# GpSimd adds eps to the variances of the mixing's norms, and the engines' orders within a round are new

**Profile.** How to read it: one execution, slowest core, us unless ns; L and a number is a source line. 1 busy time by engine, 2 the same in 40 slices (tenths; PEclk the granted TensorE clock), 3 DMA queues, 4 the chain that set the end, 5 groups by cost and what they waited for, 6 DMA issues and landing times. The chain is left out here.

```text
span 581.7 us, 10593 instructions; the slowest of 8 cores (568.1 to 581.7 us)
## 1 busy us (share of the span) xinstructions
PE 505.9 (87%) x3500; PEld 275.5 (47%) x3500; DVE 405.7 (70%) x1013; ACT 443.3 (76%) x756; POOL 168.9 (29%) x192
## 2 busy tenths in 40 slices
PE   3844999999999999999999998885889899896766
PEld 1622333333343333433334344443678788774545
DVE  2512566557878578785787668547999999987556
ACT  1442899999989999889998843953688889884554
POOL 9000222002221022210122103005657566655243
PEclk9957999999999999999999998996899999997888
DMA  7899889988988889878793155000000000000000
GB/s 190 215 126 218 218 167 172 159 142 170 179 172 155 123 169 202 181 143 138 105 148 53 19 139 165 2 1 0 1 1 2 1 2 1 2 1 1 1 2 18
DMA packets 22264, 56.76 MB, mean 98 GB/s; under 512 B 6209, under 2 KB 8642, under 8 KB 21954
## 3 DMA queue, kind: packets, MB, share of 16 engines
q1 hardware_dynamic: 22178, 56.03, 50.0%
q10 hardware_dynamic: 32, 0.07, 0.1%
HBM read 34.84 MB, written 17.04 MB: 89 GB/s over the span
## 5 line engine op out<-in xcount | busy, mean ns | idle before, releaser
L576 ACT ACTIVATE att_probs<-att_slot 128x1024 f32<-128x1024 f32 (+2 forms) x296 | 255.8, 986 | 21.0 <-PE att_slot L435 19.6
L473 PE MATMUL att_sums<-att_probs,att_v_strips 128*32 128x512 f32 (+3 forms) x1536 | 153.5, 498 | 0.0
L435 PE MATMUL att_slot<-att_q_rows,att_k_rows 49*128 49x512 f32 (+3 forms) x768 | 120.3, 400 | 18.4 <-DMA att_k_rows<-parts 8.2
L738 DVE SCALAR_TENSOR_TENSOR att_probs<-att_probs,att_causal 128x256 f32<-128x256 f32 x192 | 100.1, 559 | 32.1 <-ACT att_probs L576 31.9
L435 PEld LDWEIGHTS att_slot<-att_q_rows,att_k_rows 49*128 49x128 f32 x768 | 60.3, 190 | 130.9 <-ACT att_probs L576 82.1
L841 POOL TENSOR_TENSOR att_probs<-att_probs 128x1024 f32<-128x1024 f32 (+1 forms) x24 | 44.2, 1842 | 230.3 <-DVE att_probs L732 230.3
L473 PEld LDWEIGHTS att_sums<-att_probs,att_v_strips 128*32 128x32 f32 x1536 | 34.7, 109 | 49.7 <-issue 32.0
L646 DVE SCALAR_TENSOR_TENSOR att_lo<-att_slot,att_hi 128x1024 fp32r<-128x1024 f32 x16 | 19.6, 1224 | 37.5 <-ACT att_hi L561 37.5
L561 ACT ACTIVATE att_hi<-att_slot 128x1024 fp32r<-128x1024 f32 x16 | 16.4, 1024 | 30.8 <-PE att_slot L391 18.8
L732 DVE COPY att_probs<-att_slot 128x1024 f32<-128x1024 f32 (+1 forms) x24 | 22.9, 955 | 23.5 <-PE att_slot L435 23.5
L1460 PE MATMUL mix_ring<-mix_c_xk,mix_from_ck 128*128 128x256 f32 x112 | 27.9, 392 | 8.0 <-DVE mix_c_xk L1781 8.0
(11 more groups left out here) (253 smaller groups left out, 856.8 us busy)
## 6 DMA issues: line engine op xcount, KB each, us to landing
att_q_rows<-parts SPq DMA_DIRECT2D x96, 128.0 KB, 4.6
att_k_rows<-parts SPq DMA_DIRECT2D x96, 128.0 KB, 7.5
parts<-att_hi SPq DMA_DIRECT2D x16, 512.0 KB, 4.2
parts<-att_lo SPq DMA_DIRECT2D x16, 512.0 KB, 6.6
den<-in_xT SPq DMA_DIRECT2D x4, 512.0 KB, 8.6
rec_x_in_tok<-in_x SPq DMA_DIRECT2D x4, 512.0 KB, 6.7
num<-y_strips SPq DMA_DIRECT2D x63, 32.0 KB
den<-y_strips SPq DMA_DIRECT2D x63, 32.0 KB
```

The costliest lines, as they stand in the source:

```text
L435: mm = nc.tensor.matmul(slot[:, to:to + queries.stop - queries.start], k_rows[gi % 2][rows, h, keys], q_rows[gi % 2][rows, h, queries], st ...
L473: mm = nc.tensor.matmul(sums[STRIP * h:STRIP * h + STRIP, from_:to], v_strips[:, j, HPG * gi + h, :], probs[i % RING][:, h, from_ - lo_:to ...
L576: nc.scalar.activation(probs_of(m), scores_of(g, m), ACT.Square).then_inc(squared, 1)
L738: nc.vector.scalar_tensor_tensor(diag, diag, 1.0, causal[:, None, :].to_broadcast([P, n_heads_of(m), P]), ALU.add, ALU.mult).then_inc(prob ...
```

**Old kernel.**

| what | value |
|---|---|
| runs | 580.69, 583.47, 579.2 us; median 580.69 |
| the profiled execution | 583.54 us, span of the slowest core 581.7 us |
| spans of all cores | 568.1 to 581.7 us |
| busy in the span | PE 505.9, ACT 443.3, DVE 405.7, POOL 168.9 us |
| mixing's first norm (tm) adds of eps | 392.0 to 528.4 us |
| mixing's second norm (cm) adds of eps | 411.2 to 547.6 us |

**Reference program.**

```python
for l in range(4):
    h = layer_norm(x, ln1_w[l])                      # rsqrt(var + EPS): the norm "tm"
    prev = time_shift(h)
    k, v = mix(h, prev, tm_mix_k) @ Wk.T, mix(h, prev, tm_mix_v) @ Wv.T
    r = sigmoid(mix(h, prev, tm_mix_r) @ Wr.T)
    x = x + (r * wkv_scan(k, v, time_decay[l], time_first[l])) @ Wo.T
    h = layer_norm(x, ln2_w[l])                      # the norm "cm"
    prev = time_shift(h)
    kk = mix(h, prev, cm_mix_k) @ Wck.T
    vv = square(relu(kk)) @ Wcv.T
    rr = sigmoid(mix(h, prev, cm_mix_r) @ Wcr.T)
    x = x + rr * vv
x = layer_norm(x2 + layer_norm(x, lnf_w))            # the norms "fx" and "fs"
hidden = x @ W1 + b1
q = hidden + coefficient * sin(theta + 0.1 * hidden) # the phases of the feed-forward
x = layer_norm(x + relu(q) @ W2 + b2)                # the norm "fo"
```

**Modification.** The function `add_eps` and its two uses (tm, cm) go from VectorE; GpSimd's `rsqrt` gets the add ahead of its power, and waits for its own add's semaphore. The norms of the feed-forward (fx, fs, fo) keep VectorE's add. The order of the pieces within a slot is new on all four engines, with some lags: the output product from s - 3 to s - 2, the exponentials' arguments from the end of the slot s - 1 to the start of s - 2, tm's statistics and now its aggregate too at the end of slot s, the feed-forward one slot ahead, and the last pieces far behind so that they stand after all others.

```diff
 # VectorE
-            def add_eps(norm, r):
-                dve.wait_ge(norm["moments_done"], norms_to(norm, r))
-                after(dve, norm["rstd_done"], norms_to(norm, r - 2))
-                nc.vector.tensor_scalar(of(norm["var_eps"], r), norm["moments"][r % HELD][:, :, 1], EPS, None, ALU.add).then_inc(norm["var_done"], 1)
...
 # GpSimd
             def rsqrt(norm, r):
+                pool.wait_ge(norm["moments_done"], norms_to(norm, r))
+                after(pool, norm["xn_done"], norms_to(norm, r - 2))
+                nc.gpsimd.tensor_scalar(of(norm["var_eps"], r), norm["moments"][r % HELD][:, :, 1], EPS, None, ALU.add).then_inc(norm["var_done"], 1)
                 pool.wait_ge(norm["var_done"], norms_to(norm, r))
-                after(pool, norm["xn_done"], norms_to(norm, r - 2))
                 nc.gpsimd.tensor_tensor(of(norm["rstd"], r), of(norm["var_eps"], r), neg_half[:, :], ALU.pow).then_inc(norm["rstd_done"], 1)
```

More of the change, by code:

```diff
@@ L1358, in mixing_and_feed_forward @@
         PRODUCTS = (
[L1359 to L1364, removed]
+            ("receptance", 0, 2), ("values", 0, 2), ("c_values", 0, 4), ("turn_tm", 0, 1),
+            ("turn_cm", 0, 3), ("ff_hide", 2, 6), ("ff_hide", 3, 6), ("ff_late_hide", 3, 7),
+            ("keys", 0, 1), ("ff_late_hide", 0, 6), ("ff_late_hide", 1, 6), ("ff_late_hide", 2, 6),
+            ("c_receptance", 0, 3), ("c_keys", 1, 3), ("c_keys", 3, 3), ("c_keys", 2, 3),
+            ("ff_turn", 0, 5), ("ff_hide", 0, 5), ("c_keys", 0, 3), ("ff_output", 0, 12),
+            ("ff_hide", 1, 5), ("output", 0, 2),
         )
@@ L1509, in slot @@
             def slot(s):
-                ff(s - 7, ff_hide, 3)
-                mixed_at(s - 3, output)
                 mixed_at(s - 2, receptance)
-                ff(s - 9, ff_output)
-                ff(s - 6, ff_turn)
                 at(s - 2, values)
-                ff(s - 7, late_hide, 0)
                 whole(s - 4, c_values)
-                ff(s - 7, late_hide, 1)
-                ff(s - 6, ff_hide, 0)
                 at(s - 1, turn_tm)
                 mixed_at(s - 3, turn_cm)
-                ff(s - 6, ff_hide, 1)
                 ff(s - 6, ff_hide, 2)
-                ff(s - 7, late_hide, 2)
+                ff(s - 6, ff_hide, 3)
+                ff(s - 7, late_hide, 3)
                 at(s - 1, keys)
-                ff(s - 7, late_hide, 3)
+                ff(s - 6, late_hide, 0)
+                ff(s - 6, late_hide, 1)
+                ff(s - 6, late_hide, 2)
                 whole(s - 3, c_receptance)
+                whole(s - 3, c_keys, 1)
+                whole(s - 3, c_keys, 3)
                 whole(s - 3, c_keys, 2)
-                whole(s - 3, c_keys, 3)
+                ff(s - 5, ff_turn)
+                ff(s - 5, ff_hide, 0)
                 whole(s - 3, c_keys, 0)
-                whole(s - 3, c_keys, 1)
-            for s in range(ROUNDS + 9):
+                ff(s - 12, ff_output)
+                ff(s - 5, ff_hide, 1)
+                mixed_at(s - 2, output)
+            for s in range(ROUNDS + 12):
                 slot(s)
@@ L1656, in slot @@
             def slot(s):
-                whole(s - 4, square, 1)
+                whole(s - 4, square, 3)
+                whole(s - 4, relu_of, 0)
+                whole(s - 4, square, 2)
+                whole(s - 4, square, 0)
+                at(s - 2, exp_new)
                 at(s - 2, exp_old)
-                at(s - 2, exp_new)
+                ff(s - 9, activation_of, 1)
+                ff(s - 9, activation_of, 2)
                 at(s - 2, copy_v)
-                mixed_at(s - 2, exp_lead)
@@ L1662, in slot @@
-                whole(s - 4, exp_cr)
-                ff(s - 8, activation_of, 1)
-                mixed_at(s - 2, exp_r)
-                ff(s - 7, angle_of, 3)
[L1666 to L1674, removed]
@@ L1675, in slot @@
-                if s == FIRST_FF + 7:
-                    phase_waves(nc, act, keep["ff"])
-                ff(s - 7, sine_of, 0)
+                whole(s - 4, exp_cr)
+                ff(s - 7, angle_of, 2)
+                ff(s - 8, sine_of, 2)
+                whole(s - 4, log_cr)
+                mixed_at(s - 2, exp_r)
+                whole(s - 4, receptance_of_cr)
+                ff(s - 9, activation_of, 3)
+                mixed_at(s - 2, exp_lead)
+                at(s - 1, copy_h)
+                mixed_at(s - 2, log_r)
@@ L1678, in slot @@
+                mixed_at(s - 3, copy_ch)
+                ff(s - 8, activation_of, 0)
+                whole(s - 3, share_of_ch)
+                mixed_at(s - 2, log_bottom)
+                ff(s - 8, sine_of, 3)
+                ff(s - 7, angle_of, 3)
                 at(s - 1, copy_k)
                 mixed_at(s - 2, inverse)
-                ff(s - 8, activation_of, 3)
+                ff(s - 6, copy_x3_T)
+                ff(s - 7, sine_of, 0)
+                ff(s - 6, angle_of, 0)
+                whole(s - 3, relu_of, 1)
@@ L1681, in slot @@
                 ff(s - 7, sine_of, 1)
-                ff(s - 7, sine_of, 2)
-                ff(s - 6, angle_of, 0)
+                if s == FIRST_FF + 5:
+                    phase_waves(nc, act, keep["ff"])
                 ff(s - 6, angle_of, 1)
-                ff(s - 7, sine_of, 3)
-                ff(s - 6, angle_of, 2)
+                whole(s - 3, relu_of, 3)
+                whole(s - 3, square, 1)
                 whole(s - 3, relu_of, 2)
-                whole(s - 3, square, 2)
-                whole(s - 3, relu_of, 3)
@@ L1690, in slot @@
[L1690 to L1696, removed]
+            for s in range(ROUNDS + 9):
                 slot(s)
@@ L1756, in tm_aggregate @@
                 aggregate(tm, r)
-            def tm_add_eps(r):
-                add_eps(tm, r)
             def tm_normalise(r):
@@ L1769, in cm_aggregate @@
                 aggregate(cm, r)
-            def cm_add_eps(r):
-                add_eps(cm, r)
             def cm_normalise(r):
@@ L1959, in slot @@
             def slot(s):
-                ff(s - 5, fx_statistics)
-                ff(s - 6, normalise_x3)
-                ff(s - 10, fo_aggregate)
-                mixed_at(s - 3, add_time_mix)
-                ff(s - 5, fx_aggregate)
-                ff(s - 7, round_off, 1)
[L1966 to L1979, removed]
-                ff(s - 10, fo_add_eps)
[L1981 to L1991, removed]
+                mixed_at(s - 3, add_time_mix)
+                if 2 <= s < NCH:
+                    finish_rows(nc, dve, keep, s)
+                ff(s - 8, add_wave, 0)
+                mixed_at(s - 3, cm_statistics)
+                ff(s - 17, normalise_last)
@@ new lines, in slot @@
+                ff(s - 10, add_residual)
+                ff(s - 10, fo_statistics)
+                if s == 1:
+                    finish_sum(nc, dve, keep, 2)
+                mixed_at(s - 3, cm_aggregate)
+                mixed_at(s - 2, cap_r)
+                if s == FIRST_FF + 6:
+                    phase_coefficient()
+                ff(s - 5, normalise_x3)
+                ff(s - 10, fo_aggregate)
+                at(s - 1, tm_normalise)
+                if s == 1:
+                    negate_decay()
@@ L1992, in slot @@
+                at(s - 2, denominator)
+                mixed_at(s - 2, cap_lead)
+                mixed_at(s - 3, cm_normalise)
+                at(s - 2, numerator)
+                mixed_at(s - 2, add_denominator)
+                if s == 1:
+                    finish_rows(nc, dve, keep, 1)
+                ff(s - 7, round_off, 1)
+                if s == 1:
+                    tm_statistics(1)
+                ff(s - 10, fo_add_eps)
                 whole(s - 4, gated_values)
+                if s == 1:
+                    tm_aggregate(1)
@@ L1993, in slot @@
                 whole(s - 3, cmix_k)
                 mixed_at(s - 2, add_logs)
[L1995 to L1998, removed]
+                ff(s - 8, add_wave, 1)
                 whole(s - 4, add_channel_mix)
                 if s == 1:
-                    finish_sum(nc, dve, keep, 1)
[L2002 to L2011, removed]
+                    finish_sum(nc, dve, keep, 3)
+                ff(s - 8, add_wave, 2)
+                ff(s - 7, round_off, 2)
+                ff(s - 4, fx_statistics)
+                ff(s - 4, fx_aggregate)
+                ff(s - 4, fx_add_eps)
+                ff(s - 4, centre)
+                at(s - 1, running_maximum)
+                if s == 0:
+                    finish_sum(nc, dve, keep, 1)
@@ L2012, in slot @@
+                ff(s - 8, add_wave, 3)
                 mixed_at(s - 2, divide)
-                ff(s - 7, add_wave, 1)
                 whole(s - 3, cap_cr)
-                ff(s - 6, round_off, 0)
-                if 2 <= s < NCH:
-                    finish_rows(nc, dve, keep, s)
+                ff(s - 7, round_off, 3)
+                ff(s - 4, sum_x3)
+                ff(s - 4, fs_statistics)
                 if s != 1:
```

(30 more changed lines are left out.)

**Predicted.** The prediction took VectorE to set the pace, with TensorE close behind. 580.7 us less about 3.5 in the full rounds and about 2.5 in the drain was given as 574.5 us, range 565 to 584.

**Outcome.** Change in run time: -0.94%.

| | before | after |
|---|---|---|
| median | 580.63 us | 574.81 us |
| ratio | | 0.9906, 95% interval 0.9877 to 0.9935 |
| the profiled execution | 583.54 us | 574.12 us |
| span of its slowest core | 581.7 us | 572.3 us |

What follows compares the result with a forecast made beforehand.

Steps and rivals of the forecast that it cites:

- The step that VectorE sets the pace, and that 0.31 us of work a round taken from it make 3 to 4 us: Full rounds of the mixing: VectorE, busy 94 to 95%, loses 31 adds of eps, 4.8 us, giving 3 to 4 us.
- The sum as written: Whole kernel: 580.7 us less about 3.5 in the full rounds and about 2.5 in the drain, given as 574.5 us.
- the gain of over 1% that the forecast held most likely: Whole kernel: faster by over 1%, chance 0.48, against 0.37 for within 1% and 0.15 for slower by over 1%.
- The step that GpSimd, idle over 40% of the time, takes 0.4 us more a round without a loss: Mixing rounds: GpSimd takes VectorE's adds, about 0.4 us more a round, with the number of handovers between the engines unchanged.
- its strongest way to the other side: New order: GpSimd's variance steps delay VectorE's scans, 0.4 us in each of 15 rounds, 587 us; no chance of its own.
- The step that a round can't fall far below 8.8 us, for TensorE's sake: Full rounds: TensorE, with 8.3 us of a round's 9.14, is close behind VectorE and limits the gain.
- The step that 2 to 3 us of the drain go: Drain: 24 hidden-layer matmuls take 6.93 us on the chain; doing the first chunk's earlier saves some 2 to 3 us.

**Why the forecast time was right, and its reasons only in part.**

**The main cause.** The kernel gained 0.9% (580.63 to 574.81 us), and most of it, 3.54 of 5.15 us from the end of the recurrence on, in eleven full rounds of the mixing (101.45 to 97.91 us). Over the nine in the middle VectorE's waits fell by more than its work grew: in a round it was idle 0.51 us before and 0.10 after, and busy 8.68 and 8.87, in rounds of 9.18 and 8.97 us. In the old order it waited 0.28 us a round for ScalarE's receptance of the channel mixing, 0.16 for TensorE's output product and 0.07 for GpSimd's second power. The first two stayed when GpSimd had the adds in the old order, and when no engine had them. In the new order none of the three is left, whether VectorE, GpSimd or no engine adds. So the order takes the waits away; which of its moves does it was not taken apart.

The move of the adds pays only in that order. With GpSimd's adds in the old order a round takes 9.57 us, with the new order and VectorE's adds 9.49 (VectorE idle 0.17 and busy 9.32); only both together give 8.97. In the old order GpSimd is on the round's chain: the second norm's normalising starts as soon as GpSimd's second power has ended (467.97 against 467.93 us). So both adds are paid there, 0.59 us a round against a kernel without any add (9.57 and 8.98). The new order puts the denominator's scan and the cap between the two normalisings; the second power ends 0.19 us ahead of its use (461.95 against 462.14), and VectorE's own row of instructions, back to back, sets the round. There the two adds cost 0.71 us a round on VectorE and 0.19 on GpSimd (9.49 and 8.97 us, against 8.78 without any add).

**The step that VectorE sets the pace, and that 0.31 us of work a round taken from it make 3 to 4 us.** The size came out (3.54 us), the reason did not. The nine middle rounds gave 0.22 us each, 1.94 in all; the first and the last of the eleven gave 1.60. In the kernel before VectorE was busy 94 to 95% of the time, yet it waited in every round, and the two adds lengthened its row by 0.14 us, as each ends 0.07 us after the instruction ahead of it; with no add on either engine in the old order the round lost 0.20 us, not 0.31. It is luck that the sum came out right, as two errors cancelled: the work that VectorE was rid of was worth more in the new order (0.52 us a round), and the order by itself was worth less than nothing in the rounds (9.18 to 9.49). The sum as written, 580.7 less 3.5 and 2.5, is 574.7 us and not 574.5; and the gain of over 1% that the forecast held most likely is not what was measured (0.9%, interval 0.65 to 1.23).

**The step that GpSimd, idle over 40% of the time, takes 0.4 us more a round without a loss.** This step failed. In the old order the move made the round 0.39 us longer and the kernel 1.8% slower (interval 1.0 to 2.7%, from two runs). The forecast had such a chain as its strongest way to the other side (587 us), but expected it of the new order and at the scans' arguments; it stands in the old order, at the second norm's power, and the new order is what kept it from coming true.

**The step that a round can't fall far below 8.8 us, for TensorE's sake.** No run contradicts this: 8.78 us was the shortest round seen, with no add at all. TensorE wasn't shown to set it; VectorE had no wait over 0.04 us in that round.

**The step that 2 to 3 us of the drain go, since 24 hidden-layer matmuls on the chain (6.93 us) are shared out.** The size held at the full clock, the reason is at most half right. From the last sum of the mixing to the end the median gain is 1.46 us. On the three cores whose granted clock stayed at 1.00 it is 2.4 us (23.4 to 21.0); on the other five the clock was at 0.50 for a part of the hidden layer, and the drain 0.95 us longer. The 6.93 us were themselves read at a granted clock of 0.51 to 0.52. Where the clock stayed at 1.00 before, the same 24 matmuls took 6.03 us and the drain was no shorter for it (23.39 against 23.47 us), so in the kernel before it did not hang on their time. Of the 2.4 us some 1.2 came ahead of them, as the first chunk's normalise no longer stands between the steps of the second chunk's norms. The other 1.25 came between the second chunk's turn and the end of the last output product, where 18 hidden-layer matmuls follow that turn in place of 24; how much of it is theirs was not taken apart. This gain is the order's alone: with the new order and the adds back on VectorE seven cores took 20.98 to 21.15 us, and the old order without any add 23.27 to 23.54.

**What wasn't counted.** In the medians the start of the mixing became 1.02 us shorter and the last, thinner rounds (from the twelfth mix for the channel keys to the last sum) 1.05 us longer. They nearly cancel, and neither is shown to come of the change: the thinner rounds differ by core from 40.44 to 42.55 us before and from 40.66 to 42.31 after, and the start after from 26.71 to 27.66.

**Where VectorE's freed time went.** VectorE's busy time grew by 2.7 us although 31 adds, 5.0 us by their own durations, left it. In a round before, its second normalising takes 1.43 us beside GpSimd's two 128x256 products, against 0.59 undisturbed: 0.84 us of stretch. In a round after, the stretches are 0.22 (first normalising), 0.41 (second), 0.47 (numerator's scan) and 0.14 us (c_xk, 0.62 against 0.48): 1.24 us. That is 0.40 us more, against the 0.14 by which the adds had lengthened VectorE's row. With GpSimd's second product held back until the numerator's scan was done, the scan fell from 1.21 to 0.74 us, and the sum of logarithms rose from 0.41 to 0.95, beside the GpSimd instruction that the wait had pushed there; the round went to 9.18 us. So such a stretch is a wait of VectorE for the GpSimd instruction under way. The Trainium skill, SBUF — State Buffer, in "SBUF: two separate sides", calls the pair of ports that VectorE and GpSimd share "an exclusive lock, not a bandwidth split". The trace agrees for the 128x256 operations in that either engine is held up by the other: VectorE's scan starts 0.08 us after GpSimd's second product and takes 1.21 us in place of 0.74, and GpSimd's product of the new values takes 0.88 us, not 0.73, where VectorE's cap started 0.03 us ahead of it. For GpSimd's 128x2 power the trace shows no such hold: beside 0.70 us of it VectorE's first normalising takes its usual 0.60.

**To carry to other kernels.**

Before work is moved to an engine that is idle for half the time, look at whether something waits for that engine's last result: where the next instruction starts 0.04 us after that result, as here, what was added there was paid in full (0.59 us for two adds of 0.30). A move and the order made for it are to be judged together, as here neither alone made the kernel faster. A busy share of 95% doesn't say that the engine's work sets the pace: look at what it waits for in each round. Before a stretch is priced from one core, look at its granted clock there and on the other cores. Where VectorE and GpSimd work side by side, an instruction's time on VectorE is no constant: compare the same line's longest and shortest, and see which GpSimd operation it runs beside.

**What the runs showed of the hardware.**

- VectorE's instructions with SBUF inputs are stretched beside a GpSimd operation on 128x256: a 128x128 tensor_scalar from 0.34 to 0.75 us, a 128x256 scan from 0.74 to 1.21 and 1.26, a 128x256 sum of two tensors from 0.41 to 0.95. A 128x256 product that reads PSUM (`mix_product`) took 0.41 us beside GpSimd's `top_sum`, as elsewhere.
- It works both ways: a GpSimd product of 0.73 us took 1.17 where VectorE's scan had started 0.10 us ahead of it.
- GpSimd's add on a 128x2 tile takes 0.22 us and 0.08 us pass before its power starts, 0.30 us in all. Two of them made a round 0.59 us longer in the old order and 0.19 in the new.
- TensorE's granted clock fell to 0.50 for a part of the drain on some cores of an execution and stayed at 1.00 on others. In the changed kernel the drain took 21.94 to 21.98 us with that and 20.97 to 21.00 without; in the kernel before it took 23.26 to 23.51 with and 23.39 to 23.40 without.
